# Tridiagonal reduction step: squared length of v taken from the finished row on VectorE, dot placed ahead of the reciprocal, next column one instruction behind the dot

### Which function is being tuned?

```python
deg = jnp.sum(A, axis=0) + jnp.sum(A, axis=1) - jnp.diagonal(A)
d_inv_sqrt = jnp.where(deg > 0, jax.lax.rsqrt(deg), 0.0)
L = jnp.diag(deg) - A                                  # A is adj, 128 x 128
L_norm = d_inv_sqrt[:, None] * L * d_inv_sqrt[None, :]
_, U = jnp.linalg.eigh(L_norm)
agg = jnp.einsum('mn,bnd->bmd', U.T, features)         # 64 x 128 x 128
h = jax.nn.relu(agg @ W1 + b1)
return jnp.einsum('nm,bmd->bnd', U, h @ W2 + b2)
```

### Which lines change?

In each step ScalarE loses three operations (absolute value of the first element, its sum with the norm squared, and the sum with `SIG`). VectorE forms `w2` (twice the norm where the first element is not negative, else zero), from it s and the first element of v, and then `DEN` as the square of that first element plus `SIG`. The dot product stands ahead of the reciprocal. A new product `YB` of the column of y with GpSimd's mask `BS` stands between the two; the factor `TAU*IR2` is put on `XT4` and no longer on the dot, so that the dot enters only the last instruction of `XC`. The tile of signs is dropped, and rebuilt once behind the loop.

```diff
-                need(did(v.tensor_scalar(g, x1, 0.0, 0.5, ALU.is_ge, ALU.subtract)))
                 dve.wait_ge(s_r, k + 1)
-                v.tensor_tensor(s, sc(TWOS), g, ALU.mult).then_inc(s_s, 1)
+                w2 = did(v.scalar_tensor_tensor(out=cw(W2S), in0=x1, scalar=0.0, in1=sc(TWOS),
+                                                op0=ALU.is_ge, op1=ALU.mult))
+                xm = did(axpy(cw(XMS), sc(TWOS), -0.5, x1))
+                need(w2)
+                axpy(s, sc(TWOS), -0.5, cw(W2S)).then_inc(s_s, 1)
+                need(xm)
+                v.tensor_tensor(x1, cw(XMS), cw(W2S), ALU.add).then_inc(s_vr1, 1)
                 dve.wait_ge(s_s, k + 1)
                 axpy(V[:, k:k + 1], unit_cols[:, k + 1:k + 2], s, XC).then_inc(s_v, 1)
-                v.tensor_tensor(x1, x1, s, ALU.add).then_inc(s_vr1, 1)
-                dve.wait_ge(s_den, k + 1)
-                v.reciprocal(sm[:, IR2:IR2 + 2], sm[:, TWOS:TWOS + 2]).then_inc(s_rec, 1)
                 dve.wait_ge(s_vr1, k + 1)
+                dve.wait_ge(s_sum, k + 1)
+                den = did(axpy(sc(DEN), x1, x1, cw(SIG)))
                 dve.wait_ge(s_yr, k + 1)
                 n1 = did(dot(sc(N1), bank[0][:, J], row[:, J], scr[:, J]))
+                if k < N - 3:
+                    dve.wait_ge(s_yc, k + 1)
+                    dve.wait_ge(s_bs, k + 1)
+                    yb = did(v.tensor_tensor(sc(YB), bank[2][:, 0:1], cw(BS), ALU.mult))
+                need(den)
+                v.reciprocal(sm[:, IR2:IR2 + 2], sm[:, TWOS:TWOS + 2]).then_inc(s_rec, 1)
                 dve.wait_ge(s_rec, k + 1)
                 if k < N - 3:
-                    dve.wait_ge(s_bs, k + 1)
-                    mk = did(v.tensor_tensor(sc(MK), cw(BS), sc(IR2), ALU.mult))
+                    dve.wait_ge(s_xt, k + 1)
+                    xtt = did(v.tensor_scalar(sc(XTT), cw(XT4), sc(TAU), sc(IR2), ALU.mult, ALU.mult))
+                    need(yb)
+                    need(did(axpy(sc(YN), sc(YB), sc(IR2), delta[:, k + 2:k + 3])))
                     need(n1)
-                    kap = did(v.scalar_tensor_tensor(out=sc(KAP), in0=sc(N1), scalar=sc(TAU), in1=sc(IR2),
-                                                     op0=ALU.mult, op1=ALU.mult))
-                    need(mk)
-                    dve.wait_ge(s_yc, k + 1)
-                    need(did(axpy(sc(YN), bank[2][:, 0:1], sc(MK), delta[:, k + 2:k + 3])))
-                    need(kap)
-                    dve.wait_ge(s_xt, k + 1)
-                    axpy(XC, cw(XT4), sc(KAP), sc(YN)).then_inc(s_xc, 1)
+                    need(xtt)
+                    axpy(XC, sc(XTT), sc(N1), sc(YN)).then_inc(s_xc, 1)
...
-                a.activation(cw(ABS1), bank[1][:, k + 1:k + 2], ACT.Abs).then_inc(s_den0, 1)
                 a.activation(WB[:, k + 2:N], bank[1][:, k + 2:N], ACT.Square, accum_out=cw(SIG)).then_inc(s_sum, 1)
-                act.wait_ge(s_r, k + 1)
-                act.wait_ge(s_den0, 2 * k + 1)
-                a.activation(cw(V1SQ), sc(TWOS), ACT.Square, scale=0.5, bias=cw(ABS1)).then_inc(s_den0, 1)
-                act.wait_ge(s_sum, k + 1)
-                act.wait_ge(s_den0, 2 * k + 2)
-                a.activation(sc(DEN), cw(V1SQ), ACT.Identity, bias=cw(SIG)).then_inc(s_den, 1)
```

More of the change, by code:

```diff
@@ L142, in build @@
         VR = [sb(f"VR{h}", N) for h in range(2)]
-        sgn = sb("sgn", N)
         snorm = sb("snorm", N)
@@ L228, in build @@
         s_xr, s_yr, s_yc, s_pr = sem("x_row_done"), sem("y_row_done"), sem("y_column_done"), sem("p_row_done")
-        s_r, s_vrow, s_sum, s_den = sem("norm_done"), sem("x_row_copied"), sem("rest_squared"), sem("v_squared")
-        s_den0, s_s, s_vr1, s_flag, s_bs = sem("parts_squared"), sem("signed_norm"), sem("v_row_ready"), sem("flag_ready"), sem("mask_signed")
+        s_r, s_vrow, s_sum = sem("norm_done"), sem("x_row_copied"), sem("rest_squared")
+        s_s, s_vr1, s_flag, s_bs = sem("signed_norm"), sem("v_row_ready"), sem("flag_ready"), sem("mask_signed")
         s_sa1, s_mt, s_scaled = sem("a_column_scaled"), sem("minus_tau_ready"), sem("v_scaled")
@@ L267, in build @@
         RS, CS, DG, T0, DEG, DEG1, DC, DC1, POS, POS1, _, _, SQ, SQ1, DI, DI1, NT, NT1 = range(18)
-        NRM2, TWOS, DEN, IR2, TAU, N1, KAP, YN, MK, VP, Q = range(20, 31)
-        MTV, SA1, PC, XT4, BS, SIG, ABS1, V1SQ = range(8)
+        NRM2, TWOS, DEN, IR2, TAU, N1, YB, YN, XTT, VP, Q = range(20, 31)
+        MTV, SA1, PC, XT4, BS, SIG, W2S, XMS = range(8)
         def cw(j):
@@ L616, in _ @@
                 row = VR[k % 2]
-                x1, s, g = row[:, k + 1:k + 2], snorm[:, k:k + 1], sgn[:, k:k + 1]
+                x1, s = row[:, k + 1:k + 2], snorm[:, k:k + 1]
                 dve.wait_ge(s_vrow, k + 1)
-                need(did(v.tensor_scalar(g, x1, 0.0, 0.5, ALU.is_ge, ALU.subtract)))
                 dve.wait_ge(s_r, k + 1)
-                v.tensor_tensor(s, sc(TWOS), g, ALU.mult).then_inc(s_s, 1)
+                w2 = did(v.scalar_tensor_tensor(out=cw(W2S), in0=x1, scalar=0.0, in1=sc(TWOS),
+                                                op0=ALU.is_ge, op1=ALU.mult))
@@ L665, in _ @@
                                         in1=snorm[:, 0:N - 2], op0=ALU.add, op1=ALU.mult))
-            did(v.scalar_tensor_tensor(out=off[:, 2:N - 1], in0=off[:, 2:N - 1], scalar=2.0, in1=sgn[:, 0:N - 3],
+            link(v.tensor_scalar(WB[:, 0:N - 3], snorm[:, 0:N - 3], 0.0, 0.5, ALU.is_ge, ALU.subtract))
+            did(v.scalar_tensor_tensor(out=off[:, 2:N - 1], in0=off[:, 2:N - 1], scalar=2.0, in1=WB[:, 0:N - 3],
                                        op0=ALU.mult, op1=ALU.mult))
```

### Where does the old version spend its time?

The page is one execution under the profiler, slowest core; times in us unless marked ns, Lnnn a source line. Parts: engine busy times, 40 slices in busy tenths (PEclk is TensorE's granted clock), DMA queues, the critical chain, the costliest instruction groups (busy, mean ns, idle before and its releaser), DMA issues.

```text
span 1343.4 us, 19604 instructions
## 1 busy us (share of the span) xinstructions
PE 1036.9 (77%) x4529; PEld 764.5 (57%) x4529; DVE 972.0 (72%) x4755; ACT 663.0 (49%) x2099; POOL 235.7 (18%) x793
## 2 busy tenths in 40 slices
PE   5777777777783676830179799599899999999996
PEld 3656666666661323620056599467784444667885
DVE  6777787787789999999848755556664445455776
ACT  4555555555564796500034444111578655565555
POOL 5434444444410000000000000000000000000186
PEclk9999999999997898855579899699899999999998
DMA  5000000000000000010000000000000000000013
GB/s 152 1 1 1 1 1 1 1 1 2 1 1 1 1 1 0 1 63 1 0 1 0 0 1 0 0 0 0 1 0 0 1 0 0 1 0 1 0 36 90
DMA packets 11666, 12.40 MB, mean 9 GB/s; under 512 B 688, under 2 KB 9136, under 8 KB 11312
## 3 DMA queue, kind: packets, MB, share of 16 engines
q1 hardware_dynamic: 11568, 11.37, 2.8%
HBM read 7.17 MB, written 4.19 MB: 8 GB/s over the span
## 4 chain that ended last, share of the span: by engine, by line
PE 47%; DVE 34%; ACT 12%; issue 5%; DVEq 1%; POOL 0%; ACTq 0%; POOLq 0%
PE bank L1727 12%; PE bank L1735 8%; PE bank L1407 7%; DVE whh_sb L540 6%; DVE sg L702 3%; ACT colw L1138 3%; ACT sm L1141 3%; DVE sg L705 2%; PE bank L1627 2%; DVE RT L540 2%; ACT VR L1132 2%; PE bank L1593 2%; PE bank L1604 2%; PE bank L1638 2%; ACT OT L1350 2%
## 5 line engine op out<-in xcount | busy, mean ns | idle before, releaser
L1407 PE MATMUL bank<-RT 128*128 128x128 f32 (+62 forms) x504 | 173.7, 443 | 88.5 <-DVE RT L540 77.5
L1727 PE MATMUL bank<-H,wih_sb 128*128 128x256 f32 (+2 forms) x624 | 203.0, 474 | 2.1 <-ACT OT L1350 2.1
L1407 PEld LDWEIGHTS bank<-RT 128*128 128x128 f32 x504 | 126.2, 311 | 136.4 <-DVE RT L540 134.3
L1350 ACT ACTIVATE OT<-bank,bsum 128x256 f32<-128x256 f32 (+2 forms) x312 | 150.5, 565 | 92.9 <-PE bank L1735 78.0
L1727 PEld LDWEIGHTS bank<-H,wih_sb 128*128 128x128 f32 x624 | 117.3, 190 | 79.2 <-issue 49.0
L478 POOL TENSOR_TENSOR lnt<-stx 128x16 f32<-128x16 f32 x3 | 1.0, 338 | 713.8 <-DVE stx L1054 713.8
L1735 PE MATMUL bank<-OT,whh_sb 128*128 128x256 f32 (+2 forms) x384 | 113.8, 439 | 3.7 <-DVE OT L1043 3.7
L540 DVE SCALAR_TENSOR_TENSOR whh_sb<-sg,noff,wih_sb 128x15 f32<-128x15 f32 x504 | 95.1, 230 | 0.4
L1735 PEld LDWEIGHTS bank<-OT,whh_sb 128*128 128x128 f32 x384 | 72.0, 190 | 39.1 <-issue 13.6
L1407 PE MATMUL bank<-RT,buf 128*128 128x127 f32 (+62 forms) x252 | 84.5, 433 | 1.2 <-DVE buf L540 0.4
L1143 ACT ACTIVATE colw<-buf,mt 128x1 f32<-128x1 f32 x126 | 37.2, 295 | 81.1 <-POOL mt L419 81.1
(11 more groups left out here) (448 smaller groups left out, 2528.8 us busy)
## 6 DMA issues: line engine op xcount, KB each, us to landing
out<-X SPq DMA_DIRECT2D x16, 256.0 KB, 2.6
wih_sb<-wih SPq DMA_DIRECT2D x1, 1024.0 KB, 4.8
whh_sb<-whh SPq DMA_DIRECT2D x1, 1024.0 KB, 7.5
mat<-mats SPq DMA_DIRECT2D x1, 704.0 KB, 4.4
adj_sb<-adj SPq DMA_DIRECT2D x1, 64.0 KB, 1.8
adjT_sb<-adj_t SPq DMA_DIRECT2D x1, 64.0 KB, 2.1
X<-x SPq DMA_DIRECT2D x4, 0.5 KB, 10.2
col<-cols SPq DMA_DIRECT2D x1, 23.0 KB, 1.8
```

Of the source, the lines that this page charges most:

```text
L1350: ins = a.activation(cut(to, w), cut(gate_bank(w, h, j), w), GATE_FN[j], bias=bsum[:, 4 * (w - 1) + j:4 * (w - 1) + j + 1])
L1407: return t.matmul(dst, column.to_broadcast([N, N]), sel, start=True, stop=True)
L1727: ins = t.matmul(cut(gate_bank(w, h, j), w), wih_sb[:, w - 1, j * D:(j + 1) * D], x_in, start=(w < SKIPS or i == 0 or j in (0, 2)), stop=( ...
```

### How fast was the old version?

| what | value |
|---|---|
| median of 3 runs (range) | 1345.01 us (1343.86 to 1345.22) |
| profiled execution's own time, and its span | 1345.2 us, 1343.4 us |
| reciprocal of the steps (L627), first and last start | 13.2 us, 381.3 us, 126 times |
| busy over the span | PE 77%, VectorE (DVE) 72%, ScalarE (ACT) 49%, GpSimd (POOL) 18% |
| waits from 40 to 410 us, reciprocal (L627) for the last ScalarE operation on DEN (L1141) | 25.6 us in 108 waits |
| waits from 40 to 410 us, GpSimd (L411) for the sum of squares (L1135) | 123.1 us in 117 waits |
| starts of two one-column VectorE instructions that follow each other, L646 and L540 | 203.46 and 203.52 us |
| chain of waits from 197 to 204 us | PE bank L1407 27.0%, issue 10.6%, ACT sm L1141 8.7%, ACT colw L1138 8.7% |

### What was predicted before the run?

No engine was taken as the limit in the 126 serial steps, but the 2.92 us chain from one next column to the next. A net 0.10 us a step, taken as 11 us in all, gave 1334 us, range 1325 to 1343.

### What happened to the run time?

The edit cost 0.9% of the run time.

The changed kernel takes 1356.89 us (median of 4 runs, 1355.73 to 1358.79) against 1345.12 us: ratio 1.009, 95% interval 1.0072 to 1.0107. It is slower by 11.8 us.

What follows compares the result with a forecast made beforehand.

Steps and rivals of the forecast that it cites:

- a gain of 0.10 us a step: In the reduction's serial steps: net gain of 0.10 us each, over 125 steps some 12 us, taken as 11.
- What ends last ahead of the reciprocal: Ahead of the reciprocal, GpSimd's mask was expected to end last (202.64 before the change), the column of y just before (202.53).
- The mask would end 0.05 us earlier: GpSimd's mask would end about 0.05 us earlier once the absolute value no longer stands ahead of the squares.
- 0.04 us for the hand-over from mask to product: Hand-over ahead of the reciprocal: 0.04 us, taken from the end of the y term to the next column (203.28 to 203.32).
- 0.52 us from reciprocal to next column: Reciprocal's start to next column's start: 0.52 us, was 0.76, with 0.17 of its own, scaled mask value, 0.20 y term, hand-overs.
- reciprocal 0.14 later: In each step the reciprocal would start near 202.70, 0.14 us later than before, with 0.07 us between two short VectorE starts.
- The way to a slower kernel that it named: Later reciprocal delays A and y, which holds the reciprocal: loop 0.05 us longer, about 1351 us; chance of slower by over 0.2% 0.13.
- That y would come no later: The update of A follows the next column in VectorE's order as before, so y should come no later relative to it.
- Three ScalarE operations less: On the way to the reciprocal: three ScalarE operations go, but the reciprocal then hangs behind VectorE work; no separate size given.

### Why was the prediction wrong?

The main cause of the loss is one instruction's place. The change puts the product of the y column with GpSimd's mask ahead of the reciprocal in VectorE's program order, although the reciprocal doesn't need it; the wait for the mask so holds up the reciprocal and all that hangs on it. With these two instructions exchanged and all else of the change kept, the kernel took 1339.40 us in place of 1356.89, 5.7 us under the kernel before. With a constant in the mask's place and the order kept it took 1345.61, so 11.3 us are the wait for the mask. The wait instruction itself is not what costs: with the reciprocal directly behind the length (1341.66 us), the product kept its wait, the mask had ended 0.19 us ahead of it, and it started together with the dot's last part. The exchange gave 6.2 us more than the constant: the product then starts while the reciprocal runs, and the next column came 1.47 us behind VectorE's first operation of the step, where with the constant it came 1.52 behind (203.14 - 201.62).

The prediction was 1334 us, a gain of 0.10 us a step; the traced step lost 0.12. It rightly had the reciprocal wait for GpSimd's mask, and failed in the sizes of three terms: the end of the mask, the hand-over from the mask to the product, and the way from the reciprocal to the next column. Point by point:

- **What ends last ahead of the reciprocal.** The prediction named GpSimd's mask and not the column of y, and that was right: the mask ended at 204.28 and the column at 204.18 in the traced step. It took VectorE's own work to be done by then, and that is only just so: the dot's last part started at 204.28 as well. With a constant in the mask's place the product started with the dot's last part, 0.10 us earlier, and no more.
- **The mask would end 0.05 us earlier, as the squares on ScalarE start earlier.** This missed. Counted from the start of the step's column, GpSimd's mask operation does start earlier (1.92 us, before 1.98), but it lasts longer (0.31 us, before 0.26) and ends at 2.23 as against 2.24, so 0.04 of the 0.05 did not come. Its median over all steps is 0.307 us with the length on VectorE, and 0.265 before.
- **0.04 us for the hand-over from mask to product.** This was taken from one VectorE operation to the next. From GpSimd's mask to VectorE's product the trace shows 0.10 (204.28 to 204.38), and 0.11 in the kernel with the new order and the length still on ScalarE. The mask's end (0.04), the hand-over (0.06) and 0.01 between product and reciprocal put the reciprocal 0.25 us later than before, where 0.14 was predicted. The pair of engines need not be the reason for the size: the product has two semaphores to wait for, and from ScalarE to VectorE the traces show 0.11 us with two and 0.03 with one. No run here changed the number of waits alone.
- **0.52 us from reciprocal to next column.** It was 0.63. The scaled mask value, a `tensor_scalar` with two columns as scalars, takes 0.27 us, and the y term starts 0.19 behind it, where the sum leaves 0.07 for two short starts (0.52 less 0.17, 0.20 and two hand-overs of 0.04); that estimate came from another pair of instructions. Written as `scalar_tensor_tensor`, with all else of the change kept, it took 0.22 us, and the kernel 1351.16: 5.7 us of the miss.
- **The sum.** -0.10 + 0.11 (reciprocal later than predicted) + 0.11 (tail longer) = +0.12 us, the traced difference. No term was left out; each of three small terms was too kind, and the gain of 0.10 was the difference of two larger numbers, a way 0.24 shorter behind the reciprocal and a reciprocal 0.14 later.
- **The way to a slower kernel that it named**, a later update of the matrix A and so a later column of y that holds the reciprocal, gave 1351 us, but it isn't what happened. The last update of A ended 1.06 us behind the start of the step's column in both kernels (before 200.40 to 201.46, after 202.05 to 203.11), and the column of y 2.13 us behind it in both, ahead of the mask. That y would come no later was right.
- **Three ScalarE operations less.** Moving the length to VectorE is a gain, but small: alone, in the old order, it took 1341.46 us, 3.6 us under the kernel before. The dot ahead of the reciprocal and the new algebra alone, with the length on ScalarE, took 1362.14, 17.1 us over it.

### What carries over to other kernels?

On an engine that runs in program order, an instruction hands its wait on to all behind it, so put what waits for a slow neighbour behind what starts the longest chain, here the reciprocal; exchanging two instructions was worth 17.5 us. When a predicted gain is the difference between a later start and a shorter tail, take every hand-over from a row with the same two engines and the same number of waits, and every duration from a row with the same form of instruction. Split such a change into halves: here one half gained 3.6 us and the other lost 17.1.

### What did the runs show of the hardware?

GpSimd's mask operation took a median of 0.307 us in each kernel that forms the squared length on VectorE (the changed one, the one with the length alone on VectorE, those with the reciprocal moved), and 0.265 or 0.264 us in the two that form it on ScalarE. By line, GpSimd's mask operation in the kernel after, in the kernel before, and in the kernel with the new order and the length still on ScalarE (shortest/median/longest ns):

```profile
L412 POOL TENSOR_SCALAR colw<-dead,feed x126: 264/307/344, 12.9 to 393.0; 128x1 f32<-128x1 f32 x126
```

```profile
L413 POOL TENSOR_SCALAR colw<-dead,feed x126: 264/265/292, 13.0 to 381.1; 128x1 f32<-128x1 f32 x126
```

```profile
L413 POOL TENSOR_SCALAR colw<-dead,feed x126: 264/264/287, 13.0 to 398.1; 128x1 f32<-128x1 f32 x126
```

In the traced step of the changed kernel it runs from 203.97 to 204.28, and the squared length, with its inputs in SBUF, from 204.00 to 204.21. An earlier step of the same kernel:

```profile
51.30 0.22 DVE L539 SCALAR_TENSOR_TENSOR sm<-VR,colw 128x1 f32<-128x1 f32 x1
51.33 0.27 POOL L412 TENSOR_SCALAR colw<-dead,feed 128x1 f32<-128x1 f32 x1
```

Here the squared length starts 0.03 us ahead of the mask operation, and the mask operation takes 0.27 us. So it is over the steps of the changed kernel: a median of 0.265 us in the 46 in which the squared length starts first, and 0.309 in the 79 in which the mask operation does. The Trainium skill, page "SBUF — State Buffer", section "Who interferes with whom", states that a VectorE instruction with two SBUF inputs contends with a GpSimd instruction that reads SBUF. The 0.04 us of the traced step agree with that; the 46 steps do not show it, though the two overlap there as well. No run here moved the overlap alone, so it is not shown to be the cause.

A one-column `tensor_scalar` with two columns as scalars takes 0.27 us where the same product as `scalar_tensor_tensor` takes 0.22, and what follows it on VectorE starts later by as much (0.19 and 0.14 us behind its start).

VectorE's reciprocal in the kernel before has one semaphore to wait for, set by the ScalarE operation below, and starts 0.03 us behind its end (202.53 to 202.56). VectorE's first operation of a step in the changed kernel waits for two semaphores of ScalarE and starts 0.11 us behind the end of the last of the two operations that set them (203.35 to 203.46); the product with the mask, with two as well, starts 0.10 us behind the mask.

```profile
202.24 0.29 ACT L1141 ACTIVATE sm<-colw 128x1 f32<-128x1 f32 x1
```
